# Weight loads moved to the SyncE queue, and one staging semaphore per buffer, in a fused transformer layer on eight cores

## The diff under test

`wload` always uses the SyncE queue, where it alternated between SyncE and GpSimd. The scratch stores of the staging pass count on one semaphore for each of the two staging buffers instead of on one for both, and `stage_end` holds both counts. Eight places that wait for `stage_end` wait for the pair; three of them are shown.

```diff
@@ wload
         s = sem_w[_wi[0] % len(sem_w)]
         if queue is None:
-            queue = "sync" if (_wi[0] % 2 == 0) else "gpsimd"
+            queue = "sync"
         _wi[0] += 1
...
-    sem_st = pb.sem("dm_st")
+    sem_st = [pb.sem(f"dm_st{i}") for i in range(2)]
@@ prestage
                 t_s = pb.dma("gpsimd", scr[:, f0 // 128:f1 // 128, c, :],
                              stg[i2].ap()[:, 0:w].rearrange("p (a b) -> p a b", b=128),
-                             sem_st, deps=[t_l])
+                             sem_st[i2], deps=[t_l])
                 stgr[i2].read(t_s)
         wscr[name] = scr
-        stage_end[name] = (sem_st, sem_st.n)
+        stage_end[name] = ((sem_st[0], sem_st[0].n), (sem_st[1], sem_st[1].n))
@@ qk_front
-                        extra_deps=sres.wdeps() + [stage_end[wnm]])
+                        extra_deps=sres.wdeps() + list(stage_end[wnm]))
@@ v_mms
-                        extra_deps=sres.wdeps() + [stage_end["aWv"]])
+                        extra_deps=sres.wdeps() + list(stage_end["aWv"]))
@@ emit_ffn
                         ltg = wload(slg.ap()[:, 0:8, :], wscr["fgT"][:, hf, :, :],
-                                    extra_deps=slgr.wdeps() + [stage_end["fgT"]])
+                                    extra_deps=slgr.wdeps() + list(stage_end["fgT"]))
...
```

More of the change, by code:

```diff
@@ L569, in attn_a_quarter @@
                         sl.ap()[:, 0:8, :], wscr["aWg"][:, ec, :, :],
-                        extra_deps=sres.wdeps() + [stage_end["aWg"]])
+                        extra_deps=sres.wdeps() + list(stage_end["aWg"]))
                     sres.wrote(ltok)
@@ L765, in attn_a_quarter @@
                         sl.ap()[:], wscr["aWo"][:, f, :, :],
-                        extra_deps=sres.wdeps() + [stage_end["aWo"]])
+                        extra_deps=sres.wdeps() + list(stage_end["aWo"]))
                     sres.wrote(ltok)
@@ L838, in emit_ffn @@
                         ltg = wload(slg.ap()[:, 0:8, :], wscr["fgT"][:, hf, :, :],
-                                    extra_deps=slgr.wdeps() + [stage_end["fgT"]])
+                                    extra_deps=slgr.wdeps() + list(stage_end["fgT"]))
                         slgr.wrote(ltg)
                         ltu = wload(slu.ap()[:, 0:8, :], wscr["fuT"][:, hf, :, :],
-                                    extra_deps=slur.wdeps() + [stage_end["fuT"]])
+                                    extra_deps=slur.wdeps() + list(stage_end["fuT"]))
                         slur.wrote(ltu)
@@ L890, in emit_ffn @@
                         ltd = wload(sld.ap()[:], wscr["fdT"][:, f, :, :],
-                                    extra_deps=sldr.wdeps() + [stage_end["fdT"]])
+                                    extra_deps=sldr.wdeps() + list(stage_end["fdT"]))
                         sldr.wrote(ltd)
@@ L1149, in wo_half @@
                             sl.ap()[:], wscr["bWo"][:, f, :, :],
-                            extra_deps=sres.wdeps() + [stage_end["bWo"]])
+                            extra_deps=sres.wdeps() + list(stage_end["bWo"]))
                         sres.wrote(ltok)
```

## The computation

```python
x = L0_attn_a_hidden_states                      # (8, 2048, 1024) float32
x = x + attn_a(layernorm(x), Wq, Wk, Wv, Wg, Wo, g_norm_w)   # 8 heads, rotary, decaying causal scores, no softmax
x = x + ffn(layernorm(x), w_gate, w_up, w_down)              # int weights / 127, hidden size 3072
x = x + attn_b(layernorm(x), Wq, bq, Wk, bk, Wv, bv, Wo)     # 16 heads, full softmax attention
x = x + ffn(layernorm(x), w_gate, w_up, w_down)              # the same ffn again

# attn_a, cut:  v is 2048 wide, o is normalised per head, gated and projected
q, k, v, g = h @ Wq, h @ Wk, h @ Wv, h @ Wg
scores = einsum('bhqd,bhkd,hqk->bhqk', rope(q) * DQK ** -0.5, rope(k), decay)
o = rmsnorm(einsum('bhqk,bhkd->bhqd', scores, v)) * g_norm_w
return (o * (g * sigmoid(g))) @ Wo
# ffn:  silu(x @ wg.T) * (x @ wu.T) @ wd.T
```

## Where the time went without the edit

| | us |
|---|---|
| time, median of 2 | 5050.58 (5045.94 to 5055.22) |
| profiled execution, its own time | 5046.94 |
| span of the slowest core (core 7) | 5045.4 |
| TensorE matmul busy | 3220.3 (64%) |
| ScalarE busy | 1417.2 (28%) |
| VectorE busy | 789.5 (16%) |
| GpSimd busy | 345.8 (7%) |
| DMA in the chain that ended last | 23% |

### One profiled run, no edit

The page is one execution under the profiler, slowest core; times in us unless marked ns, Lnnn a source line. Parts: engine busy times, 40 slices in busy tenths (PEclk is TensorE's granted clock), DMA queues, the critical chain, the costliest instruction groups (busy, mean ns, idle before and its releaser), DMA issues.

```text
span 5045.4 us, 40332 instructions; the slowest of 8 cores (5021.9 to 5045.4 us)
## 1 busy us (share of the span) xinstructions
PE 3220.3 (64%) x11904; PEld 1131.0 (22%) x11904; DVE 789.5 (16%) x1459; ACT 1417.2 (28%) x2560; POOL 345.8 (7%) x542
## 2 busy tenths in 40 slices
PE   0000000056666575668979776889889898879797
PEld 0000000023233232233434332111112111134343
DVE  0000000032313423132121212000010000031211
ACT  0000000124234232242021113466644666521210
POOL 1121222100000000000000000000000000000000
PEclk9999999977887777868989888555556555589899
DMA  6645554411220112212212111000000000012123
GB/s 134 114 87 97 94 89 82 73 60 58 65 78 26 59 59 63 74 32 61 78 47 79 44 43 35 7 0 0 1 11 23 0 1 0 5 55 80 46 76 120
DMA packets 96045, 272.02 MB, mean 54 GB/s; under 512 B 14338, under 2 KB 14466, under 8 KB 95586
## 3 DMA queue, kind: packets, MB, share of 16 engines
q0 software_dynamic: 55808, 170.30, 15.2%
q1 hardware_dynamic: 40034, 99.13, 6.4%
HBM read 260.98 MB, written 52.43 MB: 62 GB/s over the span
## 4 chain that ended last, share of the span: by engine, by line
PE 56%; DMA 23%; ACT 7%; DVE 6%; issue 5%; POOL 2%; DVEq 0%; ACTq 0%; POOLq 0%; SPq 0%
PE bm_O L1076 10%; PE bm_sc L1033 10%; PE ff_gp L856 7%; PE ff_dp L903 7%; PE ff_up L865 7%; PE bp_pp L964 3%; PE aq_qp L423 2%; DMA stg<-fdT 2%; DMA stg<-fuT 2%; DMA stg<-fgT 2%; PE aq_gp L580 2%; PE aq_wo L775 2%; DVE xn_fm L365 2%; DMA aq_sl<-aWg_bfs 2%; DMA aq_sl<-aWv_bfs 2%
## 5 line engine op out<-in xcount | busy, mean ns | idle before, releaser
L1042 ACT ACTIVATE bm_ex<-bm_sc 128x512 bf16<-128x512 f32 x1024 | 551.0, 592 | 392.5 <-PE bm_sc L1033 392.4
L325 PE MATMUL ln1mp<-ln1xb,sb_i 128*128 128x512 bf16 x16 | 8.9, 559 | 996.6 <-DMA sb_lam<-c_lamT 993.0
L1076 PE MATMUL bm_O<-bm_ex,bV 128*65 128x512 bf16 x1024 | 543.4, 633 | 0.8 <-DVE bm_ex L1059 0.6
L1033 PE MATMUL bm_sc<-bQ,bK 64*128 64x512 bf16 x1024 | 526.5, 616 | 1.8 <-ACT bQ L972 1.4
L856 PE MATMUL ff_gp<-xn_fm,ff_sl 128*128 128x512 bf16 x1536 | 354.8, 385 | 76.6 <-DMA ff_sl<-fgT_bfs 76.6
L865 PE MATMUL ff_up<-xn_fm,ff_sl 128*128 128x512 bf16 x1536 | 347.2, 379 | 0.0
L903 PE MATMUL ff_dp<-ff_H,ff_sl 128*128 128x512 bf16 x1536 | 333.8, 380 | 7.0 <-DVE ff_H L877 7.0
L316 ACT ACTIVATE ln1xb<-x_fm 128x512 bf16<-128x512 f32 x16 | 9.8, 615 | 948.7 <-PE ln1mp L325 948.7
L872 ACT ACTIVATE ff_H<-ff_gp 128x1024 bf16<-128x1024 f32 x96 | 98.3, 1024 | 536.4 <-PE ff_gp L856 524.0
L325 PEld LDWEIGHTS ln1mp<-ln1xb,sb_i 128*128 128x128 bf16 x16 | 1.9, 119 | 1001.6 <-issue 1001.6
L964 PE MATMUL bp_pp<-xn_fm,bsl 128*128 128x512 bf16 x768 | 200.2, 424 | 38.0 <-DVE xn_fm L365 29.7
(11 more groups left out here) (213 smaller groups left out, 3092.0 us busy)
## 6 DMA issues: line engine op xcount, KB each, us to landing
ff_sl<-fuT_bfs SPq DMA_DIRECT2D x96, 256.0 KB, 2.8
ff_sl<-fgT_bfs POOLq DMA_DIRECT2D x96, 256.0 KB, 3.1
ff_sl<-fdT_bfs POOLq DMA_DIRECT2D x16, 768.0 KB, 4.6
ff_sl<-fdT_bfs SPq DMA_DIRECT2D x16, 768.0 KB, 4.2
aq_sl<-aWv_bfs POOLq DMA_DIRECT2D x32, 256.0 KB, 2.9
aq_sl<-aWv_bfs SPq DMA_DIRECT2D x32, 256.0 KB, 2.8
aq_sl<-aWg_bfs POOLq DMA_DIRECT2D x32, 256.0 KB, 2.9
aq_sl<-aWg_bfs SPq DMA_DIRECT2D x32, 256.0 KB, 3.0
```

What stands on the lines that cost most here:

```text
L1033: E.matmul(o, l, r, start=True, stop=True),
L1042: E.activation(o, i, AF.Exp, scale=0.125),
L1076: E.matmul(o, l, r, start=st_, stop=sp),
```

## A guess before measuring

The prediction took staging to pace the first quarter, to 445 us; the unchanged 3717 us after it gave 4162 us. Contention of 100 us, less hidden waits, and perhaps 10 us of slip led to 4250 us, range 4150 to 4370 us.

## Timing with the edit

Change in run time: -16.0%.

The kernel became faster by 16%: the ratio of after to before is 0.840, 95% interval 0.836 to 0.843. The median is 4259.0 us over 12 executions (4225.7 to 4482.4), against 5050.5 us over 10 before.

A forecast was written before the change was run, and what follows sets the result against it.

The forecast's parts named there:

- the wait for the constant lam: At the head, TensorE's first matmul waits for lam's load behind staging on GpSimd, 993 us; all weight loads on SyncE remove it.
- forecast to end at 445 us: End of attention A's first quarter: gate stage starts near 276 us, then 169 us to the quarter's end, giving 445 us.
- about 10 us of slip: In the first quarter of attention A, staging slips by perhaps 10 us through contention.
- fit ahead of it: In the first quarter, q, k and v fit ahead of the gate stage, which can start near 276 us.
- Contention: In attention A beside staging, lengthened slab loads add 50 us a quarter for two quarters, 100 us, less what other waits hide.
- two like quarters of 50 us: After the first quarter, staging lasts to about 1,050 us, so two quarters pay 50 us each.
- 36 pairs of slabs a quarter: In each quarter of attention A, some 36 pairs of slabs lengthen with their load, 50 us a quarter.
- a load half as long again: Beside staging, a slab load of 2.84 us takes half as long again, 1.4 us more.
- costs little: One queue for all loads costs little, since loads wait for slabs in the same order; no size given.
- GpSimd's descriptor work: With all loads on one queue, GpSimd is spared its descriptor work; no size given.
- the rest as it was: Everything after the first quarter took 3717 us and stays as it is, giving 4162 us without contention.
- waits that hide each other: In the two quarters beside staging, other waits hide part of the 100 us of contention; no size given.

## Afterwards

### Why the prediction was right

**The main cause is that GpSimd executes its instructions in program order, and every second slab load, with one constant (lam) of attention A, stood there behind the staging of all twelve matrices.** TensorE's first matmul waited 993 us for that constant. After the change its first q matmul came at 86 us instead of 1035 us, and attention A ran beside the staging of the weights that only later sublayers need. With all loads on SyncE but the start of attention A held until staging had ended, the kernel took 4974 us by its profile, against 4224 us with the overlap and 5045 us before. So about 750 of the 821 us are overlap and 71 us the cheaper queue (76.5 us in the stages, less 5.2 us of a later start).

**That one load stood for a whole queue.** The forecast named the wait for the constant lam, and took it that moving every load would remove it. That reading was right, and the profile's releaser alone would have misled: with lam and the other two constants on SyncE and the slab loads still alternating, TensorE waited 928 us for the first slab of aWq instead, and the time was 0.993 of before. A releaser names the instruction that came last. What held it must be looked up on the queue it stands on.

**The first quarter was forecast to end at 445 us, with about 10 us of slip on top, and its last addition into x came at 482 us.** The forecast had the path wrong here. It took the gate stage as paced by the staging of the gate weights aWg alone, at 276 us, and q, k and v to "fit ahead of it". The last store of aWg was issued at 288.4 us instead of 271.1 us, since staging slowed by 17 us and not by 10, and landed within 4.8 to 6.4 us, about 294 us. But v had to wait for its own weights aWv until 215.9 us. Then its loads took about 6 us each, and most of its matmuls ran at about half their pace (3.58 us for eight instead of 1.89), so v took 77.6 us from its first matmul to the gate's, where it took 47 us before. The gate's first matmul, at 297.9 us, was released by v and not by its weights. With the 47 us of before, v would have been done at 267 us, ahead of aWg, as forecast: what was left out is what staging does to v. From the gate on, 298 us to 482 us is 184 us, 15 us more than the 169 us before.

**Contention was sized at 100 us for the quarters after the first, and it measured 84 us.** A kernel in which the seven matrices after aWo were not staged, and staged weights of attention A were read in their place, went from the first q matmul of quarter two to the first FFN matmul in 1391.9 - 469.3 = 922.6 us, the changed kernel in 1497.9 - 491.8 = 1006.1 us. That total came out near by luck. The forecast had two like quarters of 50 us, and quarters two and three with the LayerNorm between them lost 61 and 26 us, since staging lasted only to about 1034 us. It counted 36 pairs of slabs a quarter, where the trace has 56 slab loads, so 28 pairs. And it had a load half as long again, 1.4 us more a pair, in every stage alike. In quarter two the eight pairs of v lost 69.0 - 43.0 = 26 us, 3.2 us each, and the eight of the gate 15 us, 1.9 us each. The chain of v goes through one load of each pair, and those loads took 5.6 us on average, against 2.8 us without staging, which is 19 of the 26 us. The other 6 to 7 us are matmuls at the lower clock, with a granted clock of 0.84 in the stage against 0.94: a TensorE that waits longer for slabs also lost pace here. The forecast had no term for that. Before quarter two, staging what comes after aWo cost another 22 us (469.3 us instead of 491.8 us). The Trainium skill, page "DMA: Bandwidth & Descriptors", section "Issuing engines are not separate DMA queues", says that transfers started by any engine run on the same 16 DMA engines and interleave. By that rule the trace agrees: moving loads to another queue did not shield them from staging.

**That one queue for all loads "costs little" had the right sign and left out a gain of about 59 us.** The forecast said that it spares GpSimd's descriptor work, and gave that no term. On GpSimd a slab load's issue took 537 ns, on SyncE 320 ns. The loads of v, g, q and k landed in 2.9 to 3.1 us (medians) from GpSimd before, and in 2.7 to 2.8 us with SyncE alone and nothing beside them. In that kernel without late staging quarters two to four and their LayerNorms took 922.6 us, against 2305.1 - 1337.5 = 967.6 us before, which is 45 us. In the kernel whose start was held until staging had ended they took 922.1 us. From the first FFN on another 14 us went. The same page of the Trainium skill says that issuing from several engines only saves the sequencer's issue time. Here even that did not hold, and the second queue cost time: each pair of slabs waited for the load that GpSimd issued, which started 0.59 us behind the matmuls that it waited for, where one on SyncE started 0.12 us behind them.

**The sum.** With the measured sizes in place of the forecast's: 482 us for the first quarter, 3717 us for the rest as it was, plus 84 us of contention, less 59 us for the queue, is 4224 us, the span measured. It must close, since its terms are differences within the same traces. The forecast had 455 + 3717 + 100 = 4272 us, lowered to 4250 us for waits that hide each other. Its errors, 27 us too little, 16 us and 59 us too much, partly cancelled, so the nearness to the measured time is better than the terms deserve.

**What the second half of the change is worth.** Two semaphores for the staging stores, with the loads still alternating, gave 0.998 of the time before (0.994 to 1.002). It is there for the order: now that slabs are read while later strips are stored, a count kept for both buffers could be reached by a later store's share before an earlier store is whole. The Trainium skill, same page, section "Why a DMA increments its semaphore by 16 and not by 1", states that hazard for two DMAs in flight on one semaphore; no run here shows it, and the single semaphore with all loads on SyncE wasn't tried.

### What to carry to other kernels

When a profile shows one engine's first instruction waiting for a small load for as long as a whole phase lasts, list what stands ahead of that load on its queue. Work that others wait for must not be issued from an engine whose program is full of long, dependent transfers, whichever instruction the profile names as the releaser.

An overlap is paid for where both sides use the same resource: take the length of the hidden phase, subtract what the stages that alternate between load and compute lose in it, with the clock that a waiting TensorE loses, and work out from which stage on the weights are late. Here 949 us were won at the front and 163 us given back.

### What the runs showed of the hardware

**The granted clock recorded before the first matmuls is not the clock that they got.** Before the change the windows (columns as above) give 1.00 for the idle stretch and for the 5 us after it:

```profile
0.00:993.00 993.00, 0.04 (x1) 0.07 (x1) 3.53 (x2) 5.55 (x9) 203.67 (x277) 1.00 0.54 98
993.00:998.00 5.00, 5.00 (x12) 1.75 (x13) 0.00 (x0) 4.27 (x8) 0.00 (x0) 1.00 0.00 0
```

Yet the first matmuls of that kernel took 0.59 to 0.63 us each by the timeline (start us, us, instruction), and the same form took 0.38 us a few microseconds later. Their starts, which are not modelled as the ends are, go from 0.42 us apart to 0.22 us.

```profile
993.77 0.63 PE L325 MATMUL ln1mp<-ln1xb,sb_i 128*128 128x512 bf16 x1
994.19 0.63 PE L331 MATMUL ln1sp<-ln1xq,sb_i 128*128 128x512 bf16 x1
...
998.45 0.38 PE L331 MATMUL ln1sp<-ln1xq,sb_i 128*128 128x512 bf16 x1
998.67 0.38 PE L325 MATMUL ln1mp<-ln1xb,sb_i 128*128 128x512 bf16 x1
```

In the kernel that moved only the constants, TensorE ran the first LayerNorm and then idled until 988 us, and the window is recorded at 0.50, the lower level of 1.2 GHz:

```profile
100.00:1000.00 900.00, 9.51 (x34) 3.65 (x35) 4.57 (x7) 1.79 (x3) 189.33 (x254) 0.50 0.54 93
```

The Trainium skill, page "TensorE: Matmul & The Clock Gate", part "The HAM clock gate", gives the throttled state as the default that activity releases. By that, the durations agree and the recorded 1.00 does not. It also explains the mean granted clock, 0.80 before and 0.75 after: the earlier mean holds 993 us of a reading that no matmul used, so it is no loss of clock. Without the first 1002 us the kernel before has 0.75 too, and from the first FFN on both have 0.74. From 2000 us on the changed kernel does the same work as the kernel before does some 800 us later, and the FFN's matmuls keep their mean of 387 ns against 385 ns.

**Staging gives way less than the loads beside it.** In the changed kernel the last strip's store was issued at 1030.9 us instead of 988.0 us, 4% later, while slab loads beside it took 4.7 us instead of 2.7 us, 74% longer. Load against load says the same: from 392 to 700 us the median load of a strip took 6.9 us instead of 6.5 us (fgT) and 6.8 us instead of 6.6 us (fuT), 3 to 6% longer.
